# Unread full-size matmuls beside every score tile of a softmax attention, and a ring of two banks for its maxima

**Profile.** The page is one execution under the profiler, slowest core; times in us unless marked ns, Lnnn a source line. Parts: engine busy times, 40 slices in busy tenths (PEclk is TensorE's granted clock), DMA queues, the critical chain, the costliest instruction groups (busy, mean ns, idle before and its releaser), DMA issues. The chain is left out here.

```text
span 3094.5 us, 40220 instructions
## 1 busy us (share of the span) xinstructions
PE 2470.3 (80%) x13102; PEld 1186.1 (38%) x13102; DVE 1722.4 (56%) x3824; ACT 1704.2 (55%) x3827; POOL 546.3 (18%) x699
## 2 busy tenths in 40 slices
PE   2789877878689987777878897878787898787777
PEld 1227412535323732253532462235452255224444
DVE  1754574656383466456547346564746735657473
ACT  0464365766355435666726543576663643577574
POOL 0112102121021211313001121130301122012120
PEclk9789677898887967889878896799997879799898
DMA  5201210000110121000011021000002012100000
GB/s 198 64 26 46 56 42 1 1 1 4 54 42 21 46 56 42 1 1 1 5 54 42 23 72 48 23 1 1 1 8 67 26 50 72 32 12 1 1 1 31
DMA packets 95302, 98.43 MB, mean 32 GB/s; under 512 B 12864, under 2 KB 79680, under 8 KB 94656
## 3 DMA queue, kind: packets, MB, share of 16 engines
q1 hardware_dynamic: 90992, 87.32, 9.5%
q0 software_dynamic: 4096, 8.40, 1.0%
HBM read 52.03 MB, written 42.86 MB: 31 GB/s over the span
## 5 line engine op out<-in xcount | busy, mean ns | idle before, releaser
L1240 ACT ACTIVATE stage_memory<-banks 128x512 f32<-128x512 f32 x1024 | 543.5, 598 | 344.7 <-PE banks L874 341.8
L1577 DVE TENSOR_REDUCE mx<-banks 128x1 f32<-128x512 f32 x896 | 561.0, 684 | 195.1 <-PE banks L861 193.8
L890 PE MATMUL banks<-stage_memory 128*16 128x512 f32 x2048 | 334.4, 732 | 81.6 <-ACT stage_memory L1256 81.2
L874 PE MATMUL banks<-stage_memory 51*128 51x512 bf16 x1024 | 366.8, 452 | 33.0 <-ACT stage_memory L1240 33.0
L861 PE MATMUL banks<-stage_memory 48*128 48x512 bf16 x896 | 343.1, 467 | 47.8 <-DMA stage_memory<-scr_parts 25.2
L1343 ACT ACTIVATE stage_memory<-banks,lm,nrm 128x192 f32<-128x192 f32 (+1 forms) x512 | 249.1, 513 | 0.2
L1743 POOL TENSOR_TENSOR rs<-ve,mhalf 128x4 f32<-128x4 f32 x49 | 49.7, 1016 | 1029.1 <-DVE ve L1416 1027.0
L1769 POOL TENSOR_TENSOR stage_memory<-stage_memory,tab 128x512 f32<-128x512 f32 x128 | 162.7, 1272 | 352.7 <-ACT stage_memory L1301 332.4
L1687 DVE TENSOR_REDUCE lm<-banks 128x4 f32<-128x768 f32 (+1 forms) x128 | 112.5, 879 | 147.9 <-PE banks L1070 147.6
L861 PEld LDWEIGHTS banks<-stage_memory 48*128 48x128 bf16 x896 | 64.7, 98 | 322.7 <-DVE mx L1577 173.9
L1611 DVE TENSOR_TENSOR stage_memory<-stage_memory,banks 128x352 f32<-128x352 f32 (+1 forms) x144 | 78.9, 548 | 160.8 <-PE banks L953 62.0
(11 more groups left out here) (227 smaller groups left out, 4763.3 us busy)
## 6 DMA issues: line engine op xcount, KB each, us to landing
stage_memory<-scr_parts SPq DMA_DIRECT2D x256, 96.0 KB, 2.6
scr_parts<-stage_memory SPq DMA_DIRECT2D x34, 384.0 KB, 2.6
scr_parts<-stage_memory SPq DMA_DIRECT2D x34, 256.0 KB, 2.9
stage_memory<-scr_x SPq DMA_DIRECT2D x24, 256.0 KB, 3.3
mw<-in_moe_w SPq DMA_DIRECT2D x1, 4900.0 KB, 21.4
scr_parts<-stage_memory SPq DMA_DIRECT2D x34, 128.0 KB, 2.8
scr_y<-stage_memory SPq DMA_DIRECT2D x8, 448.0 KB, 3.0
fw<-in_ffn_w SPq DMA_DIRECT2D x1, 3114.0 KB, 27.8
```

The costliest lines, as they stand in the source:

```text
L874: mm(bank[(3, 4, 6)[v % 3]][:, :], kst[rows_k, n, pair, t * 128:(t + 1) * 128], qst[rows_k, n, pair, :], start=True, stop=True).then_inc(s ...
L890: r = mm(bank[5][32 * hh:32 * hh + 16, :], vaug[u][:, t, GRP * g + hh, :], pt[(v + k) % PTB], start=(t == 0), stop=(t == NT - 1))
L1240: fn(pt[v % PTB], bank[(3, 4, 6)[v % 3]][:, :], ACT.Exp, scale=float(DH) ** -0.5) \
L1577: nc.vector.tensor_reduce(mx[n % 2][:, c:c + 1], bank[i % 3][:, :], axis=AX.X, op=ALU.max).then_inc(a_mx, 1)
```

**Starting point.**

| what | value |
| --- | --- |
| time, median of 3 runs | 3085.85 us (3078.78 to 3088.66) |
| the profiled execution: time / span | 3096.2 us / 3094.5 us |
| PE / weight loads busy | 2470.3 us (80%) / 1186.1 us (38%) |
| DVE / ACT / POOL busy | 1722.4 us (56%) / 1704.2 us (55%) / 546.3 us (18%) |
| mean granted TensorE clock | 0.848 |
| L861, scores for the maxima, x896 | 343.1 us busy, mean 467 ns |
| L874, scores for the exponentials, x1024 | 366.8 us busy, mean 452 ns |
| L890, value products, x2048 | 334.4 us busy, mean 732 ns |
| L1577, maxima on DVE, x896 | 561.0 us busy, mean 684 ns |
| L1240, exponentials on ACT, x1024 | 543.5 us busy, mean 598 ns |

**Task.**

```python
def _L0_attn_ref(x, w_qkv, w_proj, b_proj):
    ...
    attn = jnp.einsum('bhqd,bhkd->bhqk', q, k) * scale
    attn = jax.nn.softmax(attn, axis=-1)
    out = jnp.einsum('bhqk,bhkd->bhqd', attn, v)
    ...

def l2norm(t):            # in the local attention
    return t / jnp.clip(jnp.linalg.norm(t, axis=-1, keepdims=True), 1e-12)
```

**Patch.** Every round's score products are followed by unread matmuls: 128 x 128 weights (the identity) on 512 columns of a constant, into bank 2, which nothing reads any more. There is one to each of a round's four heads, and 2, 1, 2, 1 in the last two groups, which have no maxima to compute ahead; ahead of each score product of the first two groups go two. The ring of the maxima shrinks from banks 0, 1, 2 to banks 0 and 1. In the local attention the lower bound 1e-24 on the squared norms is applied by a maximum over pairs (sum, 1e-24) in place of a maximum with a constant.

```diff
+UNREAD = (1, 1, 1, 1)
+UNREAD_LAST = (2, 1, 2, 1)
+UNREAD_AHEAD = 2
...
+        sq2 = sb("sq2", [128, 2, LH, 2])
...
+                step(nc.vector.memset(sq2[:, :, :, :], 1e-24))
...
+                    def unread(count):
+
+                        for _ in range(count):
+                            mm(bank[2][:, :], identb, selb[:, 0:S], start=True, stop=True)
...
                             if s == 0:
                                 stack_loaded(l, n)
+                            unread(UNREAD_AHEAD)
                             r = mm(o[:, :], *score_operands(n, s), start=True, stop=True)
...
                             if s == 0:
                                 stack_loaded(l, n)
-                            if i >= 3:
-                                pe.wait_ge(a_mx, i - 2)
-                            mm(bank[i % 3][:, :], *score_operands(n, s), start=True, stop=True).then_inc(a_mm, 1)
+                            if l == 0 and n < 2:
+                                unread(UNREAD_AHEAD)
+                            if i >= 2:
+                                pe.wait_ge(a_mx, i - 1)
+                            mm(bank[i % 2][:, :], *score_operands(n, s), start=True, stop=True).then_inc(a_mm, 1)
...
                                     if n + 2 < NU and k >= 2:
                                         score_for_max(n + 2, t * GRP + k)
+                                    unread((UNREAD if n + 2 < NU else UNREAD_LAST)[k])
...
-                                nc.vector.tensor_reduce(mx[n % 2][:, c:c + 1], bank[i % 3][:, :], axis=AX.X,
+                                nc.vector.tensor_reduce(mx[n % 2][:, c:c + 1], bank[i % 2][:, :], axis=AX.X,
                                                         op=ALU.max).then_inc(a_mx, 1)
...
-                            link(nc.vector.tensor_reduce(a, by_head(sqr[m % 2]), axis=AX.X, op=ALU.add))
-                            ts(a, a, 1e-24, None, ALU.max).then_inc(f_ss, 1)
+                            link(nc.vector.tensor_reduce(sq2[:, m % 2, :, 0], by_head(sqr[m % 2]), axis=AX.X, op=ALU.add))
+                            nc.vector.tensor_reduce(a, sq2[:, m % 2, :, :], axis=AX.X, op=ALU.max).then_inc(f_ss, 1)
```

**After the run.** Slower: a run takes 7.8% more time than it did.

The changed kernel takes 3326.95 us (median of four runs, 3308.28 to 3336.12) beside 3084.57 us before: 1.078 times, with a 95% interval of 1.073 to 1.083. It is slower by 242 us.

A forecast was written before the change was run, and what follows sets the result against it. The prediction took VectorE to bound the attention rounds at full clock and TensorE at half clock. Its terms, -105, -40, +58 and +38 us, made net -49 us, hence 3035 us, range 2940 to 3140.

The forecast's parts named there:

- What bounds the rounds: Attention rounds: VectorE binds at full clock (2.5 us against TensorE's 1.9 us), TensorE at half clock (3.8 us).
- four rounds in ten stood at half clock: 192 full rounds: about four in ten run at half clock before the change and lose 1.3 us each.
- the 105 us of the sum: 192 full rounds: the loss at half clock goes away, -105 us.
- full-size matmuls hold the clock in the rounds: Attention stages: 1,664 added matmuls on all 128 rows and columns hold the granted clock near 1.00.
- how much of the array works decides the grant: TensorE's clock: assumed to depend on the share of the array at work, as TensorE at half clock was nearly always busy.
- full rounds at full clock grow from 2.5 to 2.8 us on TensorE, +58 us: 192 full rounds: the added matmuls lengthen each round at full clock to 2.8 us, +58 us in all.
- The term for the last two groups, -40 us: 64 rounds at the stages' ends: from 3.8 us to 10 x 0.22 + 1.05 = 3.2 us, -40 us.
- The step that was left out: Loops computing maxima ahead of the rounds: the sum has no term for their added matmuls.
- The ring: Full rounds: with two banks VectorE starves behind the value product, some 0.2 us a round, +38 us.
- The way to slower that was named: Waits for maxima's rows and output bank: clock still falls in four rounds in ten, 1.8 us more each; about 3200 us.
- the guard by pairs brings nothing: Local attention: one small VectorE operation replaces another, no change in time.

**Why the prediction was wrong.**

The main cause of the measured 242 us: the unread matmuls keep the clock up, but cost TensorE more than the clock gives back. Without those ahead of the rounds the kernel took 3225.16 us (102 us less, of which 6.5 us are a kernel before that ran that much faster beside it); without any, with the ring of two banks and the guard by pairs kept, 3115.02 us (another 110 us less). The ring and the guard alone are the remaining 37 us over the kernel before as measured beside it, 3078.05 us (25 to 84 us by the interval).

- What bounds the rounds was right. At full clock a round without other steps took 2.47 us and VectorE set it; at half clock TensorE did. That four rounds in ten stood at half clock was a fair guess: in the trace 35% of the full rounds' time did, 268 of 758 us, and half of that is 134 us to win at most, beside the 105 us of the sum.
- That full-size matmuls hold the clock in the rounds was right. In the second turn the clock went from 0.90 and 0.76 to 1.00 and 0.96 in the two layers' rounds, and from 0.59 and 0.60 to 1.00 in the last two groups. With as many matmuls on 64 rows the mean clock was 0.877, with the full-size ones 0.919, with none 0.848 to 0.868 in the executions of the kernel before. That how much of the array works decides the grant was right in part only. In the first layer's loop ahead of the second turn the clock stood at 0.89 with the full-size ones and at 0.50 with 64-row ones and three banks, TensorE being as busy; but in the second layer's loop it stood at 0.57 with the full-size ones too.
- The step that failed first: "full rounds at full clock grow from 2.5 to 2.8 us on TensorE, +58 us". Those without other steps grew from 2.47 to 3.56 us; priced over 192 rounds, as the prediction does, that is 1.09 x 192 = 209 us. Measured, the full rounds grew by 84 us together, because the time at half clock in them went from 268 to 35 us and because a round that waits for the output bank grew less (4.24 to 4.70 us). The unread matmul was priced at its streaming, 0.22 us. It takes 0.32 us to the next start, and the pair of products ahead of it 0.32 us as well, 0.10 us more on either side. Four heads of 0.64 us and 0.98 us of value products make the 3.56 us. With the same matmuls on 64 rows both spacings fell to 0.22 us, and four full-size ones in a row also started 0.22 us apart, which shows that the extra comes from going between 64-row and 128-row work and not from one more matmul or from its 128 rows. Of TensorEngine Tiling (Array Packing), Key Properties, the Trainium skill says that a change of tiling mode drains TensorE while a change of tile does not; the trace fits it, with 0.10 us for the change, a figure that the page does not give. The turning over is not the whole loss: with unread matmuls on 64 rows and three banks a round without other steps took 2.81 us, just what was forecast, and the kernel still 3278.01 us, since the clock fell to 0.862 and the loops ahead stayed long.
- The term for the last two groups, -40 us, had the same error. A round there came to 3.98 us (eight changes of 0.10 us above the 3.2 us that were reckoned), which is no less than the 3.67 us that such rounds without other steps took there before, at half clock. And only 55% of the time of these rounds was at half clock before; at full clock they took 2.38 us. The measured change is +40 us.
- The step that was left out: the loops ahead of the rounds, whose unread matmuls the sum has at nothing. In the first layer's loop VectorE was busy 20.00 of 23.62 us before, in the second turn at half clock, so a higher clock could give little. Two unread matmuls and a score product take 0.86 us at full clock and 1.51 us at half; a maximum takes 0.69 us. The loops grew by 40 and 71 us; with the ring of two alone the first was 16 us longer already, so 24.5 and 70.9 us, 95 us in all, go to the unread matmuls.
- The ring was sized too small, at 0.2 us a round, and its wait in the first layer's loop ahead was left out; by itself it costs 0.60 us in a round at full clock (3.07 against 2.47 us). In the changed kernel this is not seen, because TensorE's 3.56 us cover it: with three banks and the same unread matmuls a round took 3.56 us as well, and the kernel 3358.93 us.
- The way to slower that was named, a clock that still falls in four rounds in ten, did not happen: 7 of the 192 full rounds were mostly at half clock after, 54 before. In the rounds the loss came at the full clock; at half clock it came in the second layer's loop ahead, of which the prediction does not speak.
- That the guard by pairs brings nothing: no loss showed in its part (1310.1 us before, 1306.2 us after). It was not tried by itself.

**What to carry to other kernels.**

Before adding work to raise a clock, compare what it costs a round at full clock with what the half clock costs a round as it is: here 1.09 us in a round without other steps, against 268 us at half clock in 192 rounds, of which at most half can be won back, 0.70 us a round (an estimate from the traces). The full rounds of both layers, with all their steps, went from (344.7 + 415.9) / 192 = 3.96 us to 4.40 us in the mean. Price a matmul by the distance to its neighbours' starts, with the neighbours that it will have: between products on half the rows a full-size one cost 0.42 us, not 0.22 us. Where another engine sets the pace, as VectorE nearly did in the first layer's loop ahead, added work on TensorE can hardly win.

**What the runs showed of the hardware that was not expected.**

- Going from 64-row to 128-row matmuls or back cost 0.10 us beside the streaming, at full clock (0.32 us for 0.22 us) and at half clock alike (0.54 us for 0.43 us). From the unread matmul to the value product, both on 128 rows but with 128 and 16 columns, it was 0.32 us as well (995.74 to 996.06 us).
- A TensorE that is always busy with mostly full-size matmuls stayed at half clock for a long time. In the steps "a" of the second layer, after the change, a window and the timeline of TensorE show:

```profile
1192.00:1198.00 6.00, 6.00 (x13) 0.94 (x12) 2.77 (x4) 0.00 (x0) 0.00 (x0) 0.50 0.00 0
```

```profile
1195.23 1.04 PE L725 MATMUL banks<-selb 128*128 128x512 bf16 x2
1196.19 0.61 PE L796 MATMUL banks<-stage_memory 48*128 48x512 bf16 x1
...
1211.14 3.78 PE L842 MATMUL banks<-cst,stage_memory 128*128 128x128 f32 x16
1214.71 1.06 PE L725 MATMUL banks<-selb 128*128 128x512 bf16 x2
1215.70 0.60 PE L796 MATMUL banks<-stage_memory 48*128 48x512 bf16 x1
...
1216.79 0.39 PE L796 MATMUL banks<-stage_memory 48*128 48x512 bf16 x1
```

Two unread matmuls and a score product in turn, 1.51 us a tile; the clock read 0.50 in every window from 1186 to 1216 us, with TensorE busy all the time up to 1204 us, and the loop's mean is 0.57. It rose at 1216.3 us, behind a run of 16 matmuls of 128 x 128 weights (L842) with no score product between them. The first layer's loop began in the same way, and there the clock rose at 905.7 us, behind two more matmuls of 128 x 128 weights (L761) in a row:

```profile
902.14 0.61 PE L874 MATMUL banks<-stage_memory 48*128 48x512 bf16 x1
902.68 2.08 PE L761 MATMUL banks<-X,cst 128*128 128x512 f32 x2
904.54 1.06 PE L725 MATMUL banks<-selb 128*128 128x512 bf16 x2
905.54 0.43 PE L874 MATMUL banks<-stage_memory 48*128 48x512 bf16 x1
```

It was so in all four turns: each of these eight rises came at the end of such a run or within 1.6 us behind it, and none came out of the alternation alone. In the first layer's loop the clock then stayed up under the same alternation, and its mean is 0.89 because such a run comes early in it; in the second it fell again at 1223.1 us. By TensorE: Matmul & The Clock Gate, Part 1, the Trainium skill has activity release the throttle; here TensorE was busy 6.00 of 6.00 us from 1192 to 1198 us, and the clock stayed at 0.50. Whether the score products between the unread matmuls are what kept it down was not tried; in the kernel before the same runs stand in the first layer's loop, and the clock read 0.50 throughout.
